# A fill stage rebuilt: two load queues, float32r products for the context, real-data fillers on TensorE, and rounded maxima by a second reduction

## The edit

The raw rows of the first head are loaded on two queues and their splitting is cut into smaller pieces; GpSimd takes over the remainder of most query columns from VectorE. The context operands and the folded weights are split into high and low float32r parts, and each context product is three float32r products in place of one float32 product; the context sums are taken from the activations that make the high part. TensorE gets filler products on loaded data, before the first step, in the first two steps, and around the end of the fill. Folds are spread over nine steps in place of six. The high and low parts of the second channel block are made during the unit loop, the high one in 16 slices of 256 columns behind the exponentials. The rounded maximum is written by a second reduction in place of a cast of the first one's result, and the scaled rotation factors are made right behind the row factors.

```diff
+    ab_low = sb(O_OSB, [P, CT, 2 * D], F32R)
+    ab_high = sb(O_V + 2 * KB, [P, CT, 2 * D], F32R)
+    ctx_low = sb(O_T1, [P, CT, LC], F32R)
+    ctx_high = sb(O_RING, [P, CT, LC], F32R)
+    q_scaled = sb(O_X, [P, L])
+    warm_in = sb(O_X + 8 * KB, [P, 2, P])
+    LOW_CUT = 4 * P
+    FIRST_Q = 2 * P
...
+    def raw_rows(q, h, at, r, name, pads, count):
+        for m in range(3):
+            if m == 2:
+                q.wait_ge(S(pads), count)
+            q.dma_start(raws[at + m * DH:at + m * DH + DH, h, r], A["xT"][h * DH:(h + 1) * DH, r])\
+             .then_inc(S(name), 16)
...
+        sp.dma_start(cols[:, :], A["cols"]).then_inc(S("cols_in"), 16)
+        sp.dma_start(warm_in[:, :, :], A["tab_fwd"][:, 0, 0:2, :]).then_inc(S("warm_set"), 16)
+        raw_rows(sp, 0, 0, slice(0, HALF), "raw0_in0", "pads_set", 1)
+        raw_rows(sp, 0, 0, slice(HALF, L), "raw0_in1", "pads_set", 2)
         sp.dma_start(weights[:, :, :], A["weights"].rearrange("(g p) n -> p g n", p=P)).then_inc(S("weights_in"), 16)
         sp.dma_start(ctxT[:, :, :], A["ctxT"].rearrange("(c p) t -> p c t", p=P)).then_inc(S("ctx_in"), 16)
-        raw_rows(1, slice(0, L), "raw1_in")
+        raw_rows(sp, 1, 0, slice(0, L), "raw1_in", "pads_set_high", 3)
+        raw_rows(sp, 1, GROUP, slice(0, L), "raw1_in", "pads_set_high", 4)
         for c in range(CT):
             sp.dma_start(xT[:, c, :], A["xT"][c * P:(c + 1) * P, :]).then_inc(S(f"xT_in{c}"), 16)
+        sp.dma_start(ident[:, :], A["tab_ident"]).then_inc(S("consts_in"), 16)
         x_v = A["x"].rearrange("(n p) c -> p n c", p=P)
...
+        sp.wait_ge(S("first_tail"), 2)
+        sp.wait_ge(S("mx_ready"), 5)
...
+        rows(sp, 0, 2 * (UNITS + 1) + 1)
         send_parts(0)
-        rows(sp, 0, 2 * (UNITS + 1) + 1)
         sp.wait_ge(S("k_ones"), 1)
         sp.wait_ge(parts_out[0], 64)
         load(sp, 2, 2)
-        send_parts(1)
...
+            if h == 0:
+                send_parts(1)
+            if h == 2:
+                sp.wait_ge(parts_out[1], 64)
+                sp.wait_ge(S("kv_ps"), NCT)
+                sp.dma_start(tab_fwd[:, :, :, :], A["tab_fwd"]).then_inc(S("tabs_in"), 16)
+                sp.dma_start(tab_inv[:, :, :, :], A["tab_inv"]).then_inc(S("tabs_in"), 16)
...
+        def warm(n, bank, data):
+            for _ in range(n):
+                pe.matmul(ps[:, bank, 0:2 * P], data[:, 0, 0:P], data[:, 0:2, 0:P], start=True, stop=True)
...
+        pe.wait_ge(S("warm_set"), 16)
+        warm(6, 7, warm_in)
...
+                if n == 7:
+                    last.then_inc(S("fold_ps"), 1)
...
-                pe.wait_ge(S("ctx_in"), 16)
-                pe.wait_ge(S("ones_set"), 1)
-                pe.wait_ge(S("fold_sb"), 5)
-                pe.matmul(ps[:, 6, :], ones_row[0:1, :], bias_row[0:1, :], start=True, stop=True)\
-                  .then_inc(S("fold_ps"), 1)
+                pe.wait_ge(S("ab_high"), CT)
+                pe.wait_ge(S("ab_low"), CT)
+            if c == 0 and t == 2:
+                pe.wait_ge(S("fold_sb"), 1)
             if c == 0 and t >= 3:
                 pe.wait_ge(S("kv_sb"), t - 2)
+            if t == 0 or t * P == LOW_CUT:
+                pe.wait_ge(S("ctx_low"), c + 1 + (CT if t else 0))
             m = min(P, LC - t * P)
-            last = pe.matmul(ps[0:m, CTX_BANKS[t % 3], :], ctxT[:, c, t * P:t * P + m], ab[:, c, :],
-                             start=(c == 0), stop=(c == CT - 1))
+            at = slice(t * P, t * P + m)
+            terms = ((ctx_high, ab_high), (ctx_high, ab_low), (ctx_low, ab_high))
+            for i, (left, right) in enumerate(terms):
+                last = pe.matmul(ps[0:m, CTX_BANKS[t % 3], :], left[:, c, at], right[:, c, :],
+                                 start=(c == 0 and i == 0), stop=(c == CT - 1 and i == 2))
...
-        done, FIRST = 0, 8
+        done, FIRST, BIAS_STEP = 0, 11, 14
         use = 0
         for step in range(2 * AHEAD):
             g, half = step // 2, step % 2
                 pe.wait_ge(S("first_parts"), 2)
             elif step == 1:
                 pe.wait_ge(S("first_parts"), 3)
+            elif step == 2 * (FIRST_Q // P):
+                pe.wait_ge(S("first_tail"), 1)
             elif step == UNITS:
-                pe.wait_ge(S("first_parts"), 4)
+                pe.wait_ge(S("first_tail"), 2)
             if g == UNITS and half == 0:
                 pe.wait_ge(S("second_parts"), 2)
             if g == UNITS + 1 and half == 0:
                 pe.wait_ge(S("consts_in"), 32)
                 turn_maxima(0, use, use % 2)
                 use += 1
+                pe.wait_ge(S("fold_sb"), 4)
+                warm(2, 6, weights)
             maxima(g // UNITS, half, g % UNITS, use, use % 2)
             use += 1
-            if 2 <= step < 8:
-                for n in range(3 * (step - 2), 3 * (step - 2) + 3):
-                    fold(n)
+            if step < 2:
+                warm(1, 7, warm_in)
+            elif step < 11:
+                fold(2 * (step - 2))
+                fold(2 * (step - 2) + 1)
+            if step == BIAS_STEP:
+                pe.wait_ge(S("ones_set"), 1)
+                pe.wait_ge(S("fold_sb"), 3)
+                pe.matmul(ps[:, 6, :], ones_row[0:1, :], bias_row[0:1, :], start=True, stop=True)\
+                  .then_inc(S("fold_ps"), 1)
             while step >= FIRST and done < CT * NCT and done * (2 * AHEAD - 4 - FIRST) < (step + 1 - FIRST) * CT * NCT:
                 context(done)
                 done += 1
-            if step == 2 * AHEAD - 3:
-                pe.wait_ge(S("fold_sb"), 6)
+            if step == 2 * AHEAD - 4:
+                warm(2, 6, weights)
+            elif step == 2 * AHEAD - 3:
                 pe.wait_ge(S("kv_sb"), NCT)
                 for c in range(EX_RING):
                     scores(0, c)
             elif step == 2 * AHEAD - 2:
                 scores(0, 3)
+                warm(1, 7, weights)
         pe.wait_ge(S("v_set"), RING)
-        pe.wait_ge(S("k_ones"), 1)
...
+        raw_rows(act, 0, GROUP, slice(0, HALF), "raw0_in0", "pads_set_high", 1)
+        raw_rows(act, 0, GROUP, slice(HALF, L), "raw0_in1", "pads_set_high", 2)
+        act.wait_ge(S("warm_set"), 16)
+        act.activation(gvec[:, :], warm_in[:, 0, 0:CT], ACT.Copy)
+        first = [(k_ring, 2, 1, slice(0, HALF)), (q_ring, 0, 2, slice(0, FIRST_Q)), (k_ring, 2, 1, slice(HALF, L)),
+                 (q_ring, 0, 2, slice(FIRST_Q, HALF)), (q_ring, 0, 2, slice(HALF, L))]
+        for n, (ring, m, coefs, r) in enumerate(first):
+            act.wait_ge(S("coef_ready"), coefs)
+            act.wait_ge(S("raw0_in0" if n < 2 else "raw0_in1"), 16 * 6)
             act.activation(ring[0][0:RAW_ROWS, r], raw[0][:, r], ACT.Copy,
                            scale=coef[0:RAW_ROWS, m, 0:1]).then_inc(S("first_high"), 1)
...
-        def take_high(c):
+        def take_high(c, kq, r):
             act.wait_ge(S(f"xT_in{c}"), 16)
             act.wait_ge(S("rotq_ready"), 1)
-            for kq, by in enumerate((rotq, entc)):
-                act.activation(high_r[c][kq][:, :], xT[:, c, :], ACT.Copy, scale=by[:, c:c + 1])\
-                   .then_inc(S("high_ready"), 1)
+            return act.activation(high_r[c][kq][:, r], xT[:, c, r], ACT.Copy, scale=(rotq, entc)[kq][:, c:c + 1])
+        def context_high(piece, r):
+            for c in range(CT):
+                n = CT * piece + c
+                if n:
+                    act.wait_ge(S("csum_ready"), n)
+                act.activation(ctx_high[:, c, r], ctxT[:, c, r], ACT.Copy, accum_out=csum[:, n:n + 1])\
+                   .then_inc(S("csum_ready"), 1)
         act.wait_ge(S("fold_ps"), 1)
+        for e in range(CT):
+            act.activation(ab_high[:, e, :], ps[:, 4 + e, :], ACT.Copy).then_inc(S("ab_high"), 1)
+            act.activation(ab[:, e, :], ps[:, 4 + e, :], ACT.Copy).then_inc(S("ab_copied"), 1)
+        act.wait_ge(S("ctx_in"), 16)
+        context_high(0, slice(0, LOW_CUT))
+        context_high(1, slice(LOW_CUT, LC))
+        act.wait_ge(S("fold_ps"), 2)
         act.activation(bias_row[0:1, :], ps[0:1, 7, :], ACT.Copy).then_inc(S("fold_sb"), 1)
-        for e in range(CT):
-            act.activation(ab[:, e, :], ps[:, 4 + e, :], ACT.Copy).then_inc(S("fold_sb"), 1)
         act.activation(gvec[:, :], ps[:, 6, 0:2], ACT.Copy).then_inc(S("fold_sb"), 1)
         act.activation(bb[0:1, :], ps[0:1, 6, 4:5], ACT.Copy).then_inc(S("fold_sb"), 1)
-        act.wait_ge(S("fold_ps"), 2)
+        second_high()
+        act.wait_ge(S("fold_ps"), 3)
         act.activation(bias_b[:, :], ps[:, 6, :], ACT.Copy).then_inc(S("fold_sb"), 1)
         act.wait_ge(S("consts_in"), 16)
         act.activation(identb[:, :], ident[:, :], ACT.Copy).then_inc(S("consts_in"), 16)
         for t in range(NCT):
-            if t == 1:
-                second_high()
-            if t == 6:
-                take_high(0)
-            if t == 9:
```

(120 more changed lines are left out.)

## The program it belongs to

```python
# 1: self-attention, 16 heads of 16 channels, only scaled inputs
q = x * rotation_params[None, :, None, :]
k = x * entangle_params[None, :, None, :]
v = x
attn_scores = jnp.einsum('bhid,bhjd->bhij', q, k) * scale
attn_weights = jax.nn.softmax(attn_scores, axis=-1)
out = jnp.einsum('bhij,bhjd->bhid', attn_weights, v)
...
# 2: correlation with the context by FFT, best delays, weighted gather
q = queries @ Wq + bq
k = keys @ Wk + bk        # keys = values = context
v = values @ Wv + bv
corr = irfft(real and imaginary products of rfft(q), rfft(k))
...
return out @ Wo + bo
...
# 3: an int8 matrix product with a scale for each row
```

## Where the time went without the edit

| what | value |
|---|---|
| time, median of 3 | 887.38 us (885.57 to 887.39) |
| profiled execution | 885.21 us, span 883.5 us |
| busy, share of span | TensorE 90%, VectorE 85%, ScalarE 70%, GpSimd 24% |
| chain that ended last | TensorE 82%, VectorE 11%, ScalarE 5% |
| first exponential, in the span | 77.03 us |

### One profiled run, no edit

One profiled execution on the slowest core, in us unless ns is written; L12 is line 12 of the kernel. 1 busy time (PEld: TensorE's weight loads), 2 busy tenths in 40 slices (PEclk: granted clock), 3 DMA queues, 4 the chain that ended last, 5 costly groups with the idle time before them and its releaser, 6 DMA issues.

```text
span 883.5 us, 12252 instructions
## 1 busy us (share of the span) xinstructions
PE 796.1 (90%) x4583; PEld 334.1 (38%) x4583; DVE 750.4 (85%) x997; ACT 620.8 (70%) x1174; POOL 211.8 (24%) x164
## 2 busy tenths in 40 slices
PE   4998999999999999999999999999999987998032
PEld 2333333333343433333434334343334321874011
DVE  7587899999999999999999999999999820988877
ACT  2355787787787877787787877787878798512065
POOL 3296922293134440000000000000000000302345
PEclk9798999999999999999999999999999999999555
DMA  8429741505050505050504132332410000000002
GB/s 240 152 101 231 278 61 14 73 2 74 1 73 1 73 2 72 3 72 2 72 19 55 29 46 38 37 50 25 58 17 3 1 2 0 1 1 0 0 1 95
DMA packets 15813, 45.90 MB, mean 52 GB/s; under 512 B 4187, under 2 KB 10987, under 8 KB 11435
## 3 DMA queue, kind: packets, MB, share of 16 engines
q1 hardware_dynamic: 15323, 44.94, 26.1%
q10 hardware_dynamic: 432, 0.19, 0.1%
HBM read 34.10 MB, written 10.49 MB: 50 GB/s over the span
## 4 chain that ended last, share of the span: by engine, by line
PE 82%; DVE 11%; ACT 5%; issue 1%; POOL 0%; DMA 0%; SPq 0%; DVEq 0%; ACTq 0%
PE ps L453 29%; PE ps L442 28%; PE ps L421 15%; PE ps L411 3%; ACT t L722 2%; DVE t L1327 2%; DVE t L1043 1%; DVE t L1188 1%; DVE t L1121 1%; PE ps L542 1%; PE ps L545 1%; ACT t L726 1%; PE ps L462 1%; PE ps L547 1%; PE ps L544 1%
## 5 line engine op out<-in xcount | busy, mean ns | idle before, releaser
L1043 DVE TENSOR_REDUCE t<-ps 128x1 f32<-128x1024 f32 x512 | 604.9, 1220 | 62.2 <-PE ps L421 55.9
L722 ACT ACTIVATE t<-ps 128x512 f32<-128x512 f32 x1024 | 531.9, 603 | 129.8 <-PE ps L442 128.1
L442 PE MATMUL ps<-t,t 50*128 50x512 f32 x1024 | 351.2, 445 | 3.4 <-ACT t L722 1.9
L421 PE MATMUL ps<-t,t 48*128 48x512 f32 x1024 | 300.6, 455 | 9.0 <-DVE t L1035 6.2
L453 PE MATMUL ps<-t,t 128*32 128x512 f32 x2048 | 274.3, 608 | 7.9 <-ACT t L722 7.9
L442 PEld LDWEIGHTS ps<-t,t 50*128 50x128 f32 x1024 | 160.3, 185 | 292.9 <-ACT t L722 276.8
L816 POOL TENSOR_TENSOR t<-t,t 128x256 f32<-128x256 f32 (+6 forms) x56 | 87.0, 1567 | 550.3 <-DVE t L1067 540.5
L421 PEld LDWEIGHTS ps<-t,t 48*128 48x128 f32 x1024 | 121.8, 186 | 69.8 <-DVE t L1043 39.3
L816 POOL TENSOR_TENSOR t<-t 128x512 f32<-128x512 f32 (+4 forms) x44 | 76.8, 1746 | 54.9 <-DVE t L1188 51.7
L453 PEld LDWEIGHTS ps<-t,t 128*32 128x32 f32 x2048 | 40.4, 108 | 80.0 <-ACT t L722 51.6
L643 PE MATMUL ps<-t,t 128*128 128x128 bf16 x32 | 4.1, 309 | 38.3 <-ACT t L793 38.3
(11 more groups left out here) (192 smaller groups left out, 390.2 us busy)
## 6 DMA issues: line engine op xcount, KB each, us to landing
t<-k_parts SPq DMA_DIRECT2D x84, 128.0 KB, 5.2
t<-q_parts SPq DMA_DIRECT2D x84, 128.0 KB, 6.8
q_parts<-t SPq DMA_DIRECT2D x4, 1024.0 KB, 5.8
k_parts<-t SPq DMA_DIRECT2D x4, 1024.0 KB, 7.9
t<-xT SPq DMA_DIRECT2D x2, 1024.0 KB, 13.9
t<-x SPq DMA_DIRECT2D x4, 512.0 KB, 16.5
layer_out<-t SPq DMA_DIRECT2D x7, 256.0 KB, 2.2
t<-tab_fwd SPq DMA_DIRECT2D x1, 1728.0 KB, 7.1
```

What stands on the lines that cost most here:

```text
L421: last = pe.matmul(mx_ps[slot][:, n, :], q_ring[b][r, tile * P:(tile + 1) * P], k_ring[b][r, k0:k0 + CHUNK], start=True, stop=True)
L442: pe.matmul(ex_bank(e), k_ring[b][r, j * P:(j + 1) * P], q_ring[b][r, c * CHUNK:(c + 1) * CHUNK], start=True, stop=True).then_inc(S("score ...
L722: act.activation(probs[4 * (n % 2) + r][:, :], ex_bank(4 * n + r), ACT.Exp).then_inc(S("probs_ready"), 1)
L1043: dve.tensor_reduce(mx[:, g // UNITS % 2, g % UNITS, half:half + 1], mx_ps[slot], AX.XY, ALU.max).then_inc(S("mx_free"), 1)
```

## Measured

New time over old: 0.987, so faster.

The changed kernel takes 876.9 us in the median; the ratio to the kernel before is 0.987 (95% interval 0.985 to 0.990). One of four executions, 900.85 us at a lower granted clock, is left out of that ratio. The profiled execution took 877.36 us, its span 875.8 us.

What follows compares the result with a forecast made beforehand. The fill was to run near VectorE's pace, the unit loop stayed bound by TensorE; 887.4 - 14 (fill) - 3 (clock) + 1 (slices) = 871 us, between 864 and 881.

Steps and rivals of the forecast that it cites:

- The fill: Everything ahead of the first exponential at 77.03 us; forecast to end near 63 us, 14 us earlier.
- its two terms: In the fill: first maximum at about 11.3 us, then 51.3 + 2.5 us to the last maximum at 65 us.
- The first maximum: Start of VectorE's maxima in the fill: about 11.3 us, held by six fillers, where it was 12.41 us.
- the end of the last maximum: End of VectorE's 42 maxima in the fill: 11.3 + 51.3 + 2.5 gives 65 us.
- A context step: A fill step with a context product: 1.07 us on TensorE in place of 1.49, under VectorE's 1.22.
- The mis-sized term: Context products in the fill: a float32r product of 512 columns about 0.21 us, three 0.64 us.
- 3 for the clock: From 80 to 90 us the clock was 0.74; kept up by the fillers, this was to return 3 us.
- The prediction's strongest way to the slower side: TensorE at the lower clock for all 27 context steps: each about 2.1 us, some 25 us more, 896 us.
- The slices behind the exponentials: In the unit loop: 16 slices behind the exponentials were to cost some 1 us.
- The step that failed: The unit loop, bound by TensorE: the change was to take almost nothing from it.
- GpSimd's longer list: Context remainders on GpSimd before the second head: named a smaller risk, with no size given.
- The second reduction: Rounded maximum on VectorE: worth nothing, since VectorE waits in the loop.

## Afterwards

### Why the prediction was right, and where its sum was off

The prediction was 871 us, between 864 and 881; measured were 876.9 us, a ratio of 0.987 (0.985 to 0.990). The direction and the range hold, the change is 10 us in place of 16. The main cause of the gain is the shorter fill: the first exponential came at 62.72 us in place of 77.03, and from the third unit on the loop ran 16.35 us ahead of the kernel before. The main cause of what is missing is one hold in the loop: 7.4 of these 16.35 us were lost again between units 28 and 32.

- *The fill.* The prediction put the first exponential near 63 us; it came at 62.72. That the sum came out so closely is luck in part: its two terms were off in opposite directions. The first maximum was forecast at 11.3 us, held by the early fillers, and began at 10.25; without the early fillers it began at 10.5 us, so the fillers did not hold it, and it came sooner by the loads and the splitting ahead of it, which no run takes apart. From there to the end of the last maximum the prediction had 53.8 us, nearly VectorE's own time; it took 55.9. A context step was forecast at 1.07 us on TensorE, below the 1.22 us of a maximum; it took 0.91 + 0.43 = 1.34 us, so TensorE still set the pace of those steps. The mis-sized term is the float32r product of 512 columns: 0.21 us was taken from the score products, and three context products took 0.91 us, 0.30 each. With the context products put back to float32 (and GpSimd's remainders for them left out), the loop began 3.7 us later, and that is what the float32r form brought.
- *Where the 16.35 us come from.* Most of the lead was there early: the seventeenth maximum began at 31.54 us in place of 44.24, and the 12.7 us stayed about the same to the end of the fill. Ahead of it, before the change, TensorE first stood idle for 1.39 us until ScalarE had copied the folds, and then ran the first context products at half clock, from 27.2 to 37.5 us. TensorE's timeline and two windows of the kernel before show this, and a second low stretch behind the fill:

```profile
26.85 1.68 PE L406 MATMUL ps<-t,t 1*128 1x512 f32 x2 [1.39 <-ACT t L691]
```

```profile
27.20:37.50 10.30, 10.30 (x15) 2.85 (x14) 3.20 (x3) 5.00 (x5) 0.00 (x0) 0.50 0.42 134
78.40:85.30 6.90, 6.90 (x27) 2.41 (x26) 3.58 (x3) 4.23 (x9) 6.82 (x3) 0.51 0.96 131
```

The changed kernel's profile has no such stretch in the fill or right behind it. What the first one cost is an estimate: in a second profile of the changed kernel's fill the clock was 0.50 from 24.9 to 35.2 us, a stretch as long, and the loop began 4.4 us later. Behind the fill, between units 0 and 2, the lead grew from 14.52 to 16.35 us, 1.8 us, where the prediction gave 3 for the clock. By these numbers the clock accounts for some 6 us, float32r for 3.7, the earlier first maximum for 2.1; the other 4 us or so lie in the new order of folds, copies and context products, and no run isolates them.

- *The fillers.* Without any filler product the clock was 0.50 from 27 to 47 us, a stretch twice as long as in the kernel before, the loop began 12.6 us later, only 3.7 us ahead of the kernel before, and the one execution took 888.74 us. What the early ones (ahead of the first maximum and in the first two steps) did is that the first score pairs took 0.50 us in place of 0.80, which was worth 2.4 and 5.3 us up to the thirteenth maximum in the two profiles without them. The late ones (around the end of the fill) hold the clock behind the fill, as the prediction had it: it was 1.00 from 60 to 100 us in all six profiles that have them, the one without the early fillers among them, and 0.74 from 70 to 80 us in the one profile without any. The fillers do not secure the clock of the context steps, though. The prediction's strongest way to the slower side, a low clock in all context steps, is real but was shorter. Five profiles have all the fillers and differ little or not at all up to 25 us; the clock stayed up in three of them. In the other two it fell to 0.50 at 25 us, for some 10 us in one, whose loop began 4.4 us later, and for some 27 us in the other, whose loop began 11.9 us later. The engine's record ahead of the fall does not tell them apart: 4.64 or 4.65 of 5 us busy from 20 to 25 us in all five. What decides it is open, and so is how much the fillers bring in the median: of twelve executions of the same fill with them eleven lay between 874.41 and 883.11 us and one took 900.85; of seven without the early ones six lay between 877.77 and 886.75 us and one took 897.82.
- *The slices behind the exponentials.* The prediction charged 1 us for 16 activations moved into the loop, one in each of the units 1 to 16. They cost next to nothing: the lead was 16.35 us at unit 2 and 16.40 at unit 15. It fell to 16.01 at unit 16, where the last of them follows the copy of the first head's result; more than these 0.4 us they did not cost.
- *The step that failed.* The prediction took the loop as untouched by the change apart from those slices, and named GpSimd's longer list (the context remainders) only as a risk without a price. But GpSimd's list changed in the loop too: the remainders of the second channel block are now made behind the first head, and GpSimd's first long addition of the context stage, 8.92 us over 128 x 4096, waits until they are stored. So it ran from 133.88 to 142.80 us, where before it had ended at 111.78 us, 1.8 us ahead of the second head's split. There it met VectorE's subtraction of 128 x 16 that splits the third head's maxima. The subtraction took 3.04 us in place of 0.17 and ended with the addition. TensorE, which turns the split maxima, paused, and its granted clock was 0.61 and 0.71 in the windows from 140 to 150 and from 150 to 160 us. Units 28 to 32 took 18.19 us in place of 10.77: unit 29 came 3.67 us late, and the next three units, at the lower clock, lost 3.75 us more. With GpSimd's addition held back until the subtraction was done, the subtraction took 0.17 us, those units 10.77 us, the clock stayed at 1.00 from 140 to 160 us, and the ratio to the kernel before fell to 0.978 (0.974 to 0.982; from three executions of five). In all six profiles in which the addition was not held back, the subtraction, or the cast ahead of it, was held, and ended with the addition. So the hold is shown to come from the overlap of the two instructions.

  The Trainium skill ("SBUF — State Buffer", section "Who interferes with whom") says that a VectorE instruction with two SBUF inputs contends with a GpSimd instruction that reads SBUF, and that copies and casts can contend too, the later one standing still until the first ends, while a reduction never does on trn2. The traces agree: the subtraction was held to 3.04 us, the cast in its place to 4.19 us, and two reductions inside the addition took 0.28 us, as they do outside it.
- *The second reduction.* It was forecast as worth nothing, because VectorE waits in the loop. With the cast put back, one execution took 880.17 us, inside the 874.41 to 883.11 us of eight executions without that edit, but units 28 to 32 took 19.66 us in place of 18.19: the cast met the same addition 1.1 us earlier. Its worth shows in one place, under that overlap, where a reduction is not held; in the time it is not shown.
- *The end.* In the changed kernel's profile the part behind unit 248 took 152.4 us in place of 150.7. The first product pairs of the Fourier stage ran at the lower clock there:

```profile
742.90:746.40 3.50, 3.50 (x10) 2.79 (x9) 2.64 (x25) 1.08 (x2) 2.55 (x4) 0.51 0.01 2
```

In a second profile of the same loop and end the clock was 1.00 from 740 to 760 us, and that part took 150.7 us, as before the change. In all six profiles of the changed kernel and its variants in which the clock fell there the part took 152.4 to 153.4 us. So the 1.7 us are the clock's and not the change's work at the end; why it falls in one execution and not in another is open.

### What to carry to other kernels

When a change moves an engine that is off the critical path, ask which instructions of other engines its long operations will now overlap, and look for a short one that the critical engine waits for: here a 0.17 us subtraction cost 7.4 us of loop. Such a pause of TensorE was paid twice, 3.67 us as the pause and 3.75 us in the slow products behind it. And where the clock of a stage differs from one execution to the next, judge a change to it by several executions, and read the trace for the part of the time that the clock does not touch.

### What the runs showed of the hardware that was not expected

- A tiny VectorE instruction can stand until a GpSimd operation on SBUF data ends: a subtraction 3.04, 3.08, 4.11, 4.02 and 3.04 us in five profiles, a cast 4.19 us in a sixth, each ending within 0.05 us of the GpSimd operation.
- The same fill code ran at a granted clock of 1.00 in one profile, and in two others at 0.50 from 25 to 35 and from 25 to 52 us, with the same busy time ahead of it, which moved the loop's start by 4.4 and 11.9 us.
- A float32r product of 512 columns took 0.30 us with 128 rows of weights, and 0.21 us in the score pairs with 48 rows, at a granted clock of 1.00.
